# Score units of the second batch ahead of the first output projection, with the opening reordered

**Profile.** The page is one execution under the profiler, slowest core; times in us unless marked ns, Lnnn a source line. Parts: engine busy times, 40 slices in busy tenths (PEclk is TensorE's granted clock), DMA queues, the critical chain, the costliest instruction groups (busy, mean ns, idle before and its releaser), DMA issues.

```text
span 445.6 us, 10514 instructions
## 1 busy us (share of the span) xinstructions
PE 416.1 (93%) x4074; PEld 342.3 (77%) x4074; DVE 291.0 (65%) x700; ACT 237.4 (53%) x536; POOL 237.5 (53%) x314
## 2 busy tenths in 40 slices
PE   4978978999999999999999999999999999998995
PEld 4853556858988599867998599867999499856995
DVE  3673467757675686757675685856675678757464
ACT  4747716493348636493357725493357722592240
POOL 8666647372556635582566735473565812482152
PEclk9996969999999999999999999999999999999999
DMA  8894902560138002461037212371036210000000
GB/s 279 285 241 146 240 10 82 129 160 1 38 96 212 29 24 84 123 144 49 25 107 179 61 26 72 107 170 49 14 95 166 53 49 1 5 1 25 0 26 24
DMA packets 34753, 40.41 MB, mean 91 GB/s; under 512 B 4240, under 2 KB 28304, under 8 KB 34448
## 3 DMA queue, kind: packets, MB, share of 16 engines
q1 hardware_dynamic: 34704, 39.75, 33.1%
HBM read 27.94 MB, written 11.53 MB: 89 GB/s over the span
## 4 chain that ended last, share of the span: by engine, by line
PE 73%; DVE 8%; POOL 5%; ACT 5%; DMA 3%; issue 3%; SPq 2%; POOLq 0%; DVEq 0%; ACTq 0%
PE ff L760 11%; PE ff L761 10%; PE ff L762 10%; PE ybank L915 8%; PE ring L827 6%; PE ybank L760 4%; PE ring L822 3%; PE ybank L762 3%; PE ybank L761 3%; PE ybank L928 3%; POOL prob L464 3%; PE ring L887 3%; ACT prob L590 2%; PE ring L760 2%; DMA qk_parts_dram<-parts 1%
## 5 line engine op out<-in xcount | busy, mean ns | idle before, releaser
L1155 DVE TENSOR_REDUCE neg_max<-ring 128x2 f32<-128x384 f32 (+3 forms) x154 | 89.8, 636 | 27.4 <-PE ring L827 26.7
L454 POOL TENSOR_TENSOR h_lo<-h_full,h_hi 128x256 fp32r<-128x256 f32 x51 | 37.4, 740 | 101.6 <-ACT h_hi L535 101.6
L760 PE MATMUL ff<-x1T_hi,wg_lo 128*128 128x256 f32 x288 | 86.4, 300 | 0.0
L761 PE MATMUL ff<-x1T_lo,wg_hi 128*128 128x256 f32 x288 | 80.4, 279 | 0.0
L762 PE MATMUL ff<-x1T_hi,wg_hi 128*128 128x256 f32 x288 | 80.3, 279 | 0.0
L464 POOL TENSOR_SCALAR_AFFINE_SELECT prob<-prob 128x512 f32<-128x512 f32 x96 | 63.3, 688 | 11.2 <-ACT prob L590 11.1
L590 ACT ACTIVATE prob<-ring 128x512 f32<-128x512 f32 x112 | 62.2, 611 | 4.5 <-PE ring L887 4.5
L598 ACT ACTIVATE gate_t<-ff 128x256 f32<-128x256 f32 x72 | 27.7, 385 | 55.0 <-PE ff L762 55.0
L760 PEld LDWEIGHTS ff<-x1T_hi,wg_lo 128*128 128x128 f32 x288 | 54.1, 188 | 3.1 <-issue 1.3
L1180 DVE SCALAR_TENSOR_TENSOR gate_t<-gate_t,ff 128x256 f32<-128x256 f32 x72 | 30.1, 419 | 38.7 <-ACT gate_t L598 38.6
L761 PEld LDWEIGHTS ff<-x1T_lo,wg_hi 128*128 128x128 f32 x288 | 54.3, 188 | 0.0
(11 more groups left out here) (204 smaller groups left out, 1033.1 us busy)
## 6 DMA issues: line engine op xcount, KB each, us to landing
q_stack<-qk_parts_dram SPq DMA_DIRECT2D x48, 256.0 KB, 4.5
qk_parts_dram<-parts SPq DMA_DIRECT2D x72, 128.0 KB
k_stack<-qk_parts_dram SPq DMA_DIRECT2D x48, 128.0 KB, 4.3
xt_raw<-xT SPq DMA_DIRECT2D x8, 256.0 KB, 2.8
xz<-x SPq DMA_DIRECT2D x8, 256.0 KB, 2.9
out<-xz SPq DMA_DIRECT2D x7, 256.0 KB, 2.2
prob<-w_gu SPq DMA_DIRECT2D x1, 1152.0 KB, 6.8
yv<-w_gu SPq DMA_DIRECT2D x1, 1024.0 KB, 8.8
```

The costliest lines, as they stand in the source:

```text
L454: pool.tensor_tensor(h_lo[:, n, :], h_full[:, n % RING, :], h_hi[:, n, :].bitcast(F32), ALU.subtract).then_inc(h_lo_done, 1)
L760: pe.matmul(o, lhs_lo, rhs_hi, start=first, stop=False)
L761: pe.matmul(o, lhs_hi, rhs_lo, start=False, stop=False)
L1155: dve.tensor_reduce(neg_max[:, columns.start:columns.stop, i], ring[u % RING][:, 0:len(columns) * keys].rearrange("p (h k) -> p h k", k=keys),
```

**Timings so far.**

| | before |
|---|---|
| time, median of 3 runs | 445.95 us (445.01 to 448.39) |
| profiled execution: time, span | 447.3 us, 445.6 us |
| TensorE busy | 416.1 us (93%) |
| VectorE, ScalarE, GpSimd busy | 291.0, 237.4, 237.5 us |
| granted TensorE clock, whole span | 0.979 |
| granted clock 30-40, 40-50, 50-60, 60-70 us | 0.73, 0.76, 0.93, 0.73 |
| granted clock 70 to 400 us | 1.00 |
| TensorE busy 50-60 us, 70-80 us | 5.90, 7.86 us of 10 |
| TensorE busy in 50 us stretches from 100 to 400 us | 49.1 to 49.5 us |
| share of the chain that ended last | TensorE 73%, VectorE 8%, GpSimd 5%, ScalarE 5%, DMA 3% |

**Computes.**

```python
def _L0_attn_ref(x, Wq1, Wq2, Wk, Wv, Wlam, Wo):
    q1, q2, k, v = (_split_heads(x @ W, 16) for W in (Wq1, Wq2, Wk, Wv))
    q = concatenate([q1, q2], axis=1); k2 = repeat(k, 2, axis=1); v2 = repeat(v, 2, axis=1)
    scores = einsum('bhqd,bhkd->bhqk', q, k2) / sqrt(16)
    p = softmax(where(causal, scores, finfo.min))
    y = einsum('bhqk,bhkd->bhqd', p, v2)
    y = y[:, :16] - sigmoid(x @ Wlam) * y[:, 16:]
    return merge_heads(y) @ Wo
x = layernorm(x + attn(x))
# ffn: silu(x @ gate.T) * (x @ up.T) @ down.T, shared (1024) plus one expert (128)
# that is scaled by the sum of the two top router weights
x = layernorm(x + shared(x) + routed(x) * comb_w)
```

**Modification.**

- `qk_job(1, 2)`, the last projection of batch 1's queries and keys, goes behind set 5 of batch 0's first pass; its ScalarE and GpSimd steps come ahead of the exponentials.
- There are two DRAM scratches, one for even and one for odd batches; four stores of batch 1's parts are issued ahead of batch 0's maximum loads, the other five behind them, with no wait for batch 0's stack loads.
- The pv groups of batch 0 stand one by one behind the t groups 2 to 7.
- Two score units of batch 1, with their row maxima, come ahead of batch 0's yT, three more ahead of its output projection.
- The high parts of w_down are made on ScalarE in three places ahead of the exponentials, the low ones on VectorE ahead of the pv evacuations, not on GpSimd at the end of the stage.
- In every later batch the low parts of three MLP units (4, 5, 6) are made on GpSimd between the causal masks, not on VectorE.

```diff
-FIRST_QK_BEHIND = {2: 0, 3: 1}
+FIRST_QK_BEHIND = {2: 0, 3: 1, 5: 2}
 PV_BEHIND = {3: (0, 1), 5: (2, 3), 7: (4, 5, 6, 7)}
+FIRST_PV_BEHIND = {2: (0,), 3: (1,), 4: (2,), 5: (3,), 6: (4,), 7: (5, 6, 7)}
 SEAM_UNITS = 2
+FIRST_SEAM = (2, 5)
-        scratch = nc.dram_tensor("qk_parts_dram", [3, ...], BF16, kind="Internal").ap()
+        scratches = nc.dram_tensor("qk_parts_dram", [STACKS, 3, ...], BF16, kind="Internal").ap()
+        def seam_units(b):
+            return FIRST_SEAM[-1] if b == 1 else SEAM_UNITS
 # sync, iteration
+                if is_first(i):
+                    store_parts(1, range(1))
+                    store_part(1, 1, 0)
                 load_max(i)
                 if is_first(i):
-                    sp.wait_ge(stack_loaded, 16 * STACK_LOADS)
-                    store_parts(i + 1, range(QK_JOBS))
+                    store_part(1, 1, 1)
+                    store_part(1, 1, 2)
+                    store_parts(1, range(QK_JOBS - 1, QK_JOBS))
                     load_x(i)
                     load_xt(i + 2)
 # gpsimd, iteration
                 if has_next:
-                    for n in range(QK_JOBS if has_prev else QK_JOBS - 1):
+                    for n in range(QK_JOBS):
                         rest_part(i + 1, n)
                         third_part(i + 1, n)
-                if is_first(i):
-                    rest_part(1, QK_JOBS - 1)
...
                 causal(i, range(0, 1))
-                if is_first(i):
-                    third_part(1, QK_JOBS - 1)
...
                 for g in range(1, GROUPS):
                     causal(i, range(g, g + 1))
...
-                if has_prev:
-                    pool.wait_ge(h_lo_done, (i - 1) * FF_UNITS + FF_Y0)
+                    if has_prev and g - 1 in FF_SCORES:
+                        n = FF_SCORES[g - 1]
+                        h_rests(i - 1, range(n, n + 1))
+                if has_prev:
                     h_rests(i - 1, range(FF_Y0, FF_UNITS))
-                if is_first(i):
-                    for n, (units, raw) in enumerate(DOWN_PIECES):
-                        split_weight(W_GATE_UP + n + 1, wd_lo[:, units, :], raw, wd_hi[:, units, :])
 # scalar, iteration
+            def split_down(n):
+                units, raw = DOWN_PIECES[n]
+                split_weight(wd_hi[:, units, :], raw, wd_loaded[n], mlp_w_hi_done)
                 if is_first(i):
                     split_weight(wr_hi[:, :, :], wr_raw, wr_loaded)
+                    split_down(0)
                 if has_next:
                     second_part(i + 1, 1)
-                if has_next and has_prev:
+                if has_next:
                     raw_part(i + 1, 2)
                     first_part(i + 1, 2)
...
                 if is_first(i):
-                    raw_part(1, QK_JOBS - 1)
-                    first_part(1, QK_JOBS - 1)
+                    split_down(1)
+                    second_part(1, QK_JOBS - 1)
+                    split_down(2)
                     act.wait_ge(w_lo_done, W_PROJ)
                     act.wait_ge(prob_raw_done, 1)
                 exps(i, 0)
-                if is_first(i):
-                    second_part(1, QK_JOBS - 1)
...
-                if is_first(i):
-                    for n, (units, raw) in enumerate(DOWN_PIECES):
-                        split_weight(wd_hi[:, units, :], raw, wd_loaded[n], mlp_w_hi_done)
...
+                if is_first(i):
+                    values(1, 1)
                 yT_first(i)
 # tensor, iteration
                 for u in range(S_UNITS if has_prev else 0):
-                    if u >= SEAM_UNITS:
+                    if u >= seam_units(i):
                         s_unit(i, u)
...
                 if not has_prev:
-                    qk_job(1, QK_JOBS - 1)
                     pe.wait_ge(stack_loaded, 16 * STACK_LOADS)
...
-                    for pv in PV_BEHIND.get(g, ()):
+                    for pv in (PV_BEHIND if has_prev else FIRST_PV_BEHIND).get(g, ()):
                         pv_group(i, pv, has_next)
...
                 if is_first(i):
                     v_job(1, 1)
+                    pe.wait_ge(stack_loaded, 2 * (16 * STACK_LOADS))
+                    for u in range(FIRST_SEAM[0]):
+                        s_unit(1, u)
                 yT_job(i)
 # vector, iteration
-                for u in range(SEAM_UNITS, S_UNITS if has_prev else SEAM_UNITS):
+                for u in range(seam_units(i), S_UNITS if has_prev else seam_units(i)):
                     row_max(i, u)
...
+                if not has_prev:
+                    for n, (units, raw) in enumerate(DOWN_PIECES):
+                        split_mlp_weight(W_GATE_UP + n + 1, wd_lo[:, units, :], raw, wd_hi[:, units, :])
...
                     evacuate_pv(i, g)
-                    if has_prev and g in FF_SCORES:
-                        h_second(i - 1, FF_SCORES[g])
...
+                if is_first(i):
+                    for u in range(FIRST_SEAM[0]):
+                        row_max(1, u)
                 yT_second(i)
                 if i + 1 < B:
-                    for u in range(SEAM_UNITS):
+                    for u in range(FIRST_SEAM[0] if is_first(i) else 0, seam_units(i + 1)):
                         row_max(i + 1, u)
```

More of the change, by code:

```diff
@@ L120, in sem @@
             return ctx.enter_context(nc.semaphore(name))
-        scratch = nc.dram_tensor("qk_parts_dram", [3, HEAD_DIM, BLOCK_HEADS, QK_JOBS, 2 * T], BF16, kind="Internal").ap()
+        scratches = nc.dram_tensor("qk_parts_dram", [STACKS, 3, HEAD_DIM, BLOCK_HEADS, QK_JOBS, 2 * T], BF16, kind="Internal").ap()
         wp_hi, wp_lo = sb("wp_hi", [P, DK, PROJ_COLS], F32R), sb("wp_lo", [P, DK, PROJ_COLS], F32R)
@@ L300, in store_part @@
                 sp.wait_ge((qk_h_done, qk_m_done, qk_l_done)[p], b * QK_JOBS + n + 1)
-                sp.dma_start(scratch[p].rearrange("d r n t -> r d n t")[:, :, n, :], parts[:, p, n, :]).then_inc(parts_stored[p], 16)
+                sp.dma_start(scratches[b % STACKS][p].rearrange("d r n t -> r d n t")[:, :, n, :], parts[:, p, n, :]).then_inc(parts_stored[p], 16)
             def store_parts(b, jobs):
@@ L316, in load_stacks @@
                         if Q_PARTS[s] == p:
-                            sp.dma_start(q_stacks[b % STACKS][rows, :, :, :], scratch[p, :, :, 0:Q_JOBS, :]).then_inc(stack_loaded, 16)
+                            sp.dma_start(q_stacks[b % STACKS][rows, :, :, :], scratches[b % STACKS][p, :, :, 0:Q_JOBS, :]).then_inc(stack_loaded, 16)
                         if K_PARTS[s] == p:
-                            sp.dma_start(k_stacks[b % STACKS][rows, :, :, :].rearrange("p r h t -> p r (h t)"), scratch[p, :, :, Q_JOBS, :]).then_inc(stack_loaded, 16)
+                            sp.dma_start(k_stacks[b % STACKS][rows, :, :, :].rearrange("p r h t -> p r (h t)"), scratches[b % STACKS][p, :, :, Q_JOBS, :]).then_inc(stack_loaded, 16)
             def load_max(b):
@@ L718, in iteration @@
                     h_first(i - 1, FF_Y1)
-                if has_next:
+                if has_next and has_prev:
                     values(i + 1, 1)
@@ L1034, in first_scores @@
                 pe.wait_ge(stack_loaded, (b + 1) * (16 * STACK_LOADS))
-                for u in range(SEAM_UNITS):
+                for u in range(FIRST_SEAM[0] if b == 1 else 0, seam_units(b)):
                     s_unit(b, u)
@@ L1187, in mlp_unit @@
                                          ALU.mult).then_inc(h_done, 1)
[L1189 to L1192, removed]
             def evacuate_pv(b, g):
```

**Forecast.** The last six batches were taken as keeping TensorE nearly always busy at full clock, so the change acts on the opening, up to about 80 us. 0.6 - 2.8 - 1.3 = -3.5 us gives 442.4 us, range 439.0 to 446.2.

**Effect.** About level: a run takes 0.38% less time than it did.

| | before | after |
|---|---|---|
| time, median of 20 runs each | 446.95 us (445.01 to 449.88) | 445.7 us (443.11 to 448.47) |
| ratio of the times | | 0.9962, 95% interval 0.9944 to 0.9979 |
| profiled execution: time, span | 447.3 us, 445.6 us | 443.91 us, 442.2 us |
| TensorE, VectorE, ScalarE, GpSimd busy | 416.1, 291.0, 237.4, 237.5 us | 412.6, 279.3, 237.5, 248.1 us |
| granted clock 30-40, 40-50, 50-60, 60-70, 70-80 us | 0.73, 0.76, 0.93, 0.73, 1.00 | 0.69, 0.96, 1.00, 1.00, 0.83 |

The changed kernel is 0.38% or 1.7 us faster by the ratio of the times, half of the 3.5 us that was forecast. The profiled pair alone would have said 3.4 us.

The account below looks back on a forecast made before the run.

Parts of the forecast that it names:

- the low h: Steady batches: three h lows of 0.74 us move to GpSimd between the causal masks; ScalarE paces that stage; zero effect.
- the score units: Batch 0, yT to first norm: two units' maxima, 1.28 us, leave the path; three more leave the loop; 1.3 us gained once.
- the 2.8 us of the sum: Batch 0's y: with w_down lows earlier on VectorE, two subtractions and the reciprocal's product give 0.8 + 0.8 + 1.2 us.
- The stage ahead of it: Batch 0's score stage: early stores delay its start, most of that comes back inside it; net +0.6 us.
- four stores ahead of the maximum loads: Same queue, before batch 0's score stage: four stores cost about 2.6 us and the stage starts that much later.
- a wait of ScalarE: Batch 0's score stage: ScalarE waited 2.00 us for TensorE behind two pv groups in a row; spread pv groups remove this.

**Why the prediction was wrong in size.**

**The cause of the measured 1.7 us.** The gain comes from the changed opening, and the move of the low h of three MLP units from VectorE to GpSimd in the later batches adds nothing to it. The changed opening alone made the kernel 2.6 us faster (ratio 0.9942, 0.9919 to 0.9965), the whole change 1.7 us (0.9962), and the low h alone, on the kernel before, gave 1.0028 (0.9996 to 1.0061). By these ratios the low h took away about 0.9 us. Each of the two comparisons for it touches zero, and the opening with the lows on GpSimd in the last iteration only measured 0.9966 (0.9943 to 0.9989), so the loss may be smaller; a gain of 0.3% is excluded. Two terms of the sum were wrong, the low h and the score units; in yT (the transposed attention output of a batch) and x1T (the transposed result of its first norm) the traces have milestones to price them.

**Step missed: the low h, priced at zero.** The prediction said that ScalarE paces the steady stage, GpSimd has room, and the move is worth nothing. In the kernel before ScalarE didn't pace it: in each of these batches the chain that ended last went from a low h on VectorE (0.85 us, where the same operation takes 0.42 us elsewhere) through the norm's statistics and GpSimd's step of the norm to the causal masks. With the lows on GpSimd this part of the chain was gone, and each of the batches 2 to 6 became 0.25 us shorter, 50.76 to 50.5 us, in every trace that has them there, 1.24 us in all. This saving was given back in the granted clock. In four of four traces with the lows on GpSimd in the steady batches the clock stood at 1.2 GHz for 3.4 us behind the last yT, shortly after TensorE had stood idle for 1.78 us, and 8.9 us from yT to x1T became 10.3 us; in four of four others the clock stayed at 2.4 GHz behind the same idle time. From batch 1's yT to the last x1T the two add up to a loss of 0.1 to 0.4 us in the traces, which lies inside the intervals of both comparisons; the rest of the 0.9 us has no cause that a trace shows. Over all runs of each kernel the mean granted clock went from 0.978 to 0.973 with the lows alone, and from 0.985 to 0.981 on the new opening, and within the runs of one kernel 0.001 of mean clock goes with about 0.25 us of time (a fit over all runs), so these differences stand for 1.0 to 1.3 us: again about what the shorter batches save. Taking the lows out of the last iteration alone left the half clock in place, so it isn't the work just ahead of it that matters. Why shorter batches end in it, and where the rest of the lower clock lies in the runs without a trace, stays open. On the price of such a stretch, the Trainium skill (TensorE: Matmul & The Clock Gate, Terms) puts the penalty at about the throttled time times one half, an estimate of 1.7 us for 3.4 us. The measured 1.43 to 1.5 us is a little under it.

**Term that was mis-sized: the score units at the seam, 1.3 us.** The prediction took the row maxima of two score units, 1.28 us, off the path between yT and the first norm. They weren't on it. In the kernel before, VectorE stood idle for 1.91 us behind those maxima until TensorE had finished the output projection, and TensorE ran it at half clock. The operation that adds the input, in VectorE's timeline of the kernel before, the bracket being the wait:

```profile
65.01 0.69 DVE L1232 TENSOR_TENSOR xz<-ybank,xz 128x512 f32<-128x512 f32 x1 [1.91 <-PE ybank L762]
```

With the w_down split alone moved, the units still in their old place and the clock at full, this addition came 3.08 us behind yT, and with the units moved 3.08 us; yT to x1T took 12.61 and 12.59 us. The kernel before had 4.42 and 13.95 us, and what it had more was the clock's, not the maxima's. The three units that left the loop behind gave nothing either: from the yT of batch 0 to that of batch 1 it was 46.92 us with the old order and 46.86 and 46.89 us in the two traces of the new order that had full clock all the way. The size from the runs is zero for the order itself.

**What came as forecast.** The lows of w_down ran on GpSimd beside batch 0's y; without them the subtraction of y takes 0.43 us instead of 1.25 us, the product of the reciprocal 0.18 us instead of 1.39 us, and the way from the last pv evacuation to yT 6.0 us instead of 8.8 us. That is the 2.8 us of the sum. The opening's measured 2.6 us is near it, but not the same 2.8 us, since the steps ahead of it gained and lost on their own.

**The stage ahead of it, forecast at +0.6 us: other mechanism.** The prediction charged 2.6 us for four stores ahead of the maximum loads and took 2.0 us back for a wait of ScalarE that the spread pv groups remove. The wait did go. But the stores were too dear in the sum: counted from the transpose of the maxima, the stage started 3.79 us later in the kernel before, 4.74 us in the changed one and 3.44 us with the maximum loads issued first, so they cost 1.3 us (over the four traces with the stores first it is 3.75 to 5.08 us), and even that was free, as the first mask stood 8.05 us behind the transpose with the stores first and 8.06 us with the loads first, and the time stayed (0.9962 and 0.9975, overlapping). What set it was a wait that the prediction missed: w_down's lows on VectorE, right behind the gate weights' lows, held one GpSimd subtraction for 6.1 us that takes 1.2 us alone, and the first mask, 5.50 us behind the transpose in the kernel before, came 2.55 us later.

A second cost was left out: the last projection of batch 1's queries and keys now stands inside batch 0's first pass, and the transpose came at 31.9 to 33.2 us in the five traces of the new opening and at 31.2 us in the three of the old one. Against both stands the shorter way from the first mask to the last pv evacuation, 12.5 to 13.1 us in the three traces of the new opening with a mean granted clock of 0.77 from 30 to 52 us, and 14.9 and 15.1 us in two of the old one at that clock. So at equal clock the stage, from the transpose on, took 20.6 to 21.2 us instead of 20.4 to 20.6 us, near the forecast's +0.6 us, but by other terms.

With only the w_down split moved, the same crowding stretched GpSimd's step from 1.3 to 4.1 us, the stage ended 2.0 us later in the trace, and of the 2.8 us only 1.3 us were left in the time (0.9970, 0.9944 to 0.9995). That the job ahead and the spread pv groups bring the total back to 2.6 us is the remainder of two ratios whose intervals overlap; they were not run one by one.

By the Trainium skill (SBUF — State Buffer, SBUF: two separate sides) the port pair that VectorE and GpSimd share is an exclusive lock, not a split of the bandwidth. The trace agrees, since GpSimd's subtraction ended 1.0 us after VectorE's last two-input operation, about the length it has alone.

Two agreements are luck. The profiled pair differs by 3.4 us, near the forecast. And the measured 445.7 us lies inside the forecast range of 439.0 to 446.2 us, although that was counted from 445.95 us, the median of three runs, where 20 runs of the kernel before give 446.95 us.

**What to carry to other kernels.**

Moving work between VectorE and GpSimd moves the collision with it: ask what stands on the other engine at the new time, and whether a mask or an evacuation waits behind it. Before an operation is counted as gain, check that the next one on its engine did not wait for something else behind it. Price a gain of a few tenths of a per cent with many timed runs, and part by part: here one part won 0.6% by 12 runs, while the other, which looked better in every steady batch of every trace, won nothing. And before an engine is called the one that paces a stage, read the chain that ended last there: here it went through the very operation that was moved.

**What the runs showed of the hardware.**

- A GpSimd subtraction of 128x512 float32 takes 1.16 to 1.27 us alone, and 4.13 to 6.10 us when VectorE runs subtractions with two SBUF inputs back to back; in the other direction a product of 128x16 on VectorE went from 0.17 to 1.39 us. A VectorE product that reads PSUM took 0.41 to 0.42 us in both settings.
- A repeatable way to lose the clock: 3.4 us at 1.2 GHz behind the same idle time of 1.78 us, in four of four traces of kernels whose earlier batches were 0.25 us shorter, in none of four others. It cost 1.4 to 1.5 us each time.
- The same kernel's runs spread over 5 us, from 443.1 to 448.5 us for the changed one, and the mean granted clock of a run goes with most of it: 0.987 in the fastest, 0.971 in the slowest.
